# Graph attention layer: attention units in groups of four, and both programs in one block

## What was changed

In periods 1 to 6 the units go in groups of four: scores, 12 slots, scores, 6 slots, scores, 6 slots and the rank step, scores, then the products of all units still open (the four of the group before). The ring of `prob` grows from four to eight places, the new four in the space of `tq`. Takes of projections, loads of x and the rank step of ScalarE and VectorE move to other units. The careful program is no longer in a second block: every engine loads the flag and branches in the one block; VectorE does so ahead of the last three hidden tiles, GpSimd ahead of its last scales and SyncE ahead of the stores, and what comes behind stands in the other arm of the branch.

```diff
+RING = 8
+GROUP = 4
+PIECES = (0, 3 * KT, 9 * KT // 2, 6 * KT)
...
+    def prob_at(u):
+        at = u % RING
+        return mem["prob"][:, at] if at < PR else mem["prob_late"][:, at - PR]
+    def grouped(u):
+        return UNITS <= u < UNITS * LAST
...
     def done_tasks(u):
+        if grouped(u):
+            both = fill[u - u % QT][0]
+            return {2: list(both[:1]), 3: list(both[1:])}.get(u % QT, [])
...
-            if u >= PR:
-                act.wait_ge(pv_ok, u - PR + 1)
-                act.wait_ge(added, add_at[u - PR])
+            if u >= RING:
+                act.wait_ge(pv_ok, u - RING + 1)
+                act.wait_ge(added, add_at[u - RING])
...
+        def project_piece(both, piece):
+            if piece == 0:
+                for task in both:
+                    free_bank(task)
+                    wait_operands(task)
+            for n in range(PIECES[piece], PIECES[piece + 1]):
+                part, k, i = n // (3 * KT), n % (3 * KT) // 3, n % 3
+                if n == 3 * KT:
+                    pe.wait_ge(halves, place[both[-1]] + 1 - first_both + (both[0] != ("V", 0, 0)))
+                both_products(both, part, k, i)
+            if piece == len(PIECES) - 2:
+                for task in reversed(both):
+                    rank_product(task)
...
+        done = 0
         for u in range(0, len(units), 2):
+            if grouped(u):
+                if u % GROUP == 0:
+                    for v in range(u, u + GROUP):
+                        scores(v)
+                        if v < u + GROUP - 1:
+                            project_piece(fill[u][0], v - u)
+                    for v in range(done, u):
+                        products(v)
+                    done = u
+                continue
             scores(u)
...
+    def end_by_flag(eng, name, finish):
+        eng.wait_ge(guard_all, 3)
+        flag = eng.value_load(scr["out_of_range"][0:1, 0:1], min_val=0, max_val=1)
+        with eng.If(flag > 0):
+            if finish:
+                finish()
+            eng.drain().then_inc(fast_end, 1)
+            eng.wait_ge(fast_end, 5)
+            again[name](eng)
+        if finish:
+            with eng.Else():
+                finish()
...
-        with ExitStack() as second, nc.Block() as block:
-            again = attempt(nc, io, scr, regions(second, nc), careful=True)
-            def if_out_of_range(eng, work):
-                flag = eng.value_load(scr["out_of_range"][0:1, 0:1], min_val=0, max_val=1)
-                with eng.If(flag > 0):
-                    work(eng)
```

More of the change, by code:

```diff
@@ L1206, in fast_regions @@
     in_turn([("kst", [P, PAIRS, 2, CH], F32R), ("v", [P, 2, QT, D])], [("w12", [P, WR, 2, 2 * D], F32R)])
-    in_turn([("q", [P, 2, PAIRS, T], F32R), ("tq", [P, 2, KT, T], F32R)], [("hg", [P, 2, H, T], F32R)])
+    with ExitStack() as stack:
+        sb("q", [P, 2, PAIRS, T], F32R, stack=stack)
+        sb("tq", [P, 2, KT, T], F32R, stack=stack)
+    in_turn([("below_late", [P, 2, PAIRS, T]), ("prob_late", [P, RING - PR, 2, T])], [("hg", [P, 2, H, T], F32R)])
     sb("xt", [P, KT, CH])
@@ L1240, in fast_regions, with fast @@
     return mem
-def fast(nc, io, scr, mem):
+def fast(nc, io, scr, mem, again):
+    fast_end = nc.alloc_semaphore("f_fast_end")
     WEIGHTS = "QKV"
@@ L1346, in fast @@
         "f_hi_ok", "f_lo_ok", "up_ok", "gelu_ok", "g_lo_ok", "down_ok"))
-    hx_ok, y_ok, out_ok, out_done, guard_ok, guard_all = (sem(n) for n in (
-        "hx_ok", "y_ok", "out_ok", "out_done", "guard_ok", "guard_all"))
+    y_ok, out_ok, out_done, guard_ok, guard_all = (sem(n) for n in (
+        "y_ok", "out_ok", "out_done", "guard_ok", "guard_all"))
     dve_tasks = [t for t in tasks if t[0] != "V"]
@@ L1425, in x_tiles @@
             return {0: [(1, 0), (1, 1)], 2: [(1, 2), (1, 3)], 10: [(2, 0), (2, 1)], 12: [(2, 2), (2, 3)]}.get(at, [])
-        return [(p + 2, (2, 6, 8, 10).index(at))] if p + 2 < NC and at in (2, 6, 8, 10) else []
+        return [(p + 2, (2, 6, 7, 10).index(at))] if p + 2 < NC and at in (2, 6, 7, 10) else []
     def edge_steps(u):
@@ L1451, in rank_due @@
         p, at = u // UNITS, u % UNITS
-        return [1] if u == 7 else [p + 1] if 0 < p < NC - 1 and at == 0 else []
+        return [1] if u == 7 else [p + 1] if 0 < p < NC - 1 and at == 1 else []
     def sync(sp):
@@ L1577, in sync, with store @@
         out_rows = io["out"].rearrange("(q p) d -> q p d", p=P)
[L1578 to L1581, removed]
+        def store():
+            for q in range(QT):
+                sp.wait_ge(out_ok, q + 1)
+                sp.dma_start(out_rows[q], ht[:, q]).then_inc(out_done, 16)
+            sp.wait_ge(out_done, 16 * QT)
+        end_by_flag(sp, "sync", store)
     def gpsimd(pool):
@@ L1631, in gpsimd, with last_scales @@
                     inverse_std(1, q)
-        for q in range(QT):
-            inverse_std(2, q)
+        def last_scales():
+            for q in range(QT):
+                inverse_std(2, q)
+        end_by_flag(pool, "gpsimd", last_scales)
     def weights_lo(eng, kind, half):
@@ L1724, in take @@
                 c, q = task[1:]
+                if c > 1:
+                    act.wait_ge(pv_ok, UNITS * (c - 2) + UNITS - QT + q + 1)
                 act.activation(v_sb[:, c % 2, q], result, ACT.Copy, scale=x_rstd[:, c % 3, q:q + 1]).then_inc(act_took, 1)
@@ L1819, in scalar @@
             act.wait_ge(scores_ok, 2 * u + 2)
-            act.activation(prob[:, u % PR], score_banks(u)[:], ACT.Exp, bias=top[:, 3, m:m + 1], scale=scale).then_inc(exp_ok, 2)
+            act.activation(prob_at(u), score_banks(u)[:], ACT.Exp, bias=top[:, 3, m:m + 1], scale=scale).then_inc(exp_ok, 2)
             if u == UNITS * LAST:
@@ L1870, in scalar @@
                 split(f + 3)
+        end_by_flag(act, "scalar", None)
     def vector(dve):
@@ L1992, in mask @@
             dve.wait_ge(exp_ok, 2 * u + 2)
-            dve.tensor_tensor(prob[:, u % PR], prob[:, u % PR], edge[:, p % 2, j].unsqueeze(1).broadcast_to([P, 2, T]),
+            dve.tensor_tensor(prob_at(u), prob_at(u), edge[:, p % 2, j].unsqueeze(1).broadcast_to([P, 2, T]),
                               ALU.mult).then_inc(prob_ok, 1)
@@ L2007, in add_probs @@
                 dve.wait_ge(rank_sum_ok, 1)
-                first = prob[:, (u - 1) % PR]
+                first = prob_at(u - 1)
             else:
@@ L2011, in add_probs @@
                 first = sums[:, m]
-            dve.tensor_tensor(sums[:, m], first, prob[:, u % PR], ALU.add).then_inc(added, 1)
+            dve.tensor_tensor(sums[:, m], first, prob_at(u), ALU.add).then_inc(added, 1)
         def inverse_den(q):
@@ L2101, in vector @@
                 mask(u)
-            add_probs(u)
+            if not grouped(u):
+                add_probs(u)
             for task in done_tasks(u):
@@ L2159, in vector, with hidden @@
         take(("H", 3))
-        for f in range(FT):
+        def hidden(f):
             dve.wait_ge(gelu_ok, f + 1)
@@ L2172, in vector @@
                 dve.wait_ge(filled, place["H", q] + 1)
-                dve.tensor_tensor(ht[:, q], ht[:, q], x_own[:, q], ALU.add).then_inc(hx_ok, 1)
+                dve.tensor_tensor(ht[:, q], ht[:, q], x_own[:, q], ALU.add).then_inc(end_rows_ok, 1)
             if f == 10:
@@ L2179, in total @@
             if q == 0:
-                dve.wait_ge(hx_ok, QT)
+                dve.wait_ge(end_rows_ok, 2 * QT)
             dve.tensor_tensor(ht[:, q], attn_bank(q), ht[:, q], ALU.add).then_inc(y_ok, 1)
@@ L2187, in result, with last_rows @@
                               ALU.subtract, ALU.mult).then_inc(out_ok, 1)
[L2189 to L2194, removed]
+        def last_rows():
+            for f in range(FT - 3, FT):
+                hidden(f)
+            for q in range(QT):
+                total(q)
+                if q > 0:
+                    result(q - 1)
+            result(QT - 1)
+        for f in range(FT - 3):
+            hidden(f)
+        end_by_flag(dve, "vector", last_rows)
     def down_count(f, q=QT - 1):
@@ L2261, in project, with both_products @@
                 rank_product(task)
+        def both_products(both, part, k, i):
+            a, b = ((0, 0), (1, 0), (0, 1))[i]
+            for n, task in enumerate(both):
+                x, y = product(task, (UPPER, LOWER)[(n + part) % 2], k, a, b)
+                last = pe.matmul(task_bank(task), x, y, start=((part, k, i) == (0, 0, 0)), stop=False)
+                if (k, i) == (KT - 1, 2) and (part == 0 or task == ("V", 0, 0)):
+                    last.then_inc(halves, 1)
+        def project_piece(both, piece):
[11 more added lines that the diff above has]
+                    rank_product(task)
         def project_both(both, part):
@@ L2271, in project_both @@
             for k in range(KT):
[L2272 to L2277, removed]
+                for i in range(3):
+                    both_products(both, part, k, i)
             if part == 1:
@@ L2340, in products @@
```

(17 more changed lines are left out.)

## The computation

```python
# x: (4096, 512) f32, adj: (4096, 4096) 0/1, D=512, H=8 heads of HD=64
hs = layer_norm(x, ln1_scale, ln1_bias)          # sources
ht = layer_norm(h_target, ln1_scale, ln1_bias)   # targets
q = (ht @ Wq + bq).reshape(T, H, HD) / sqrt(HD)
k = (hs @ Wk + bk).reshape(S, H, HD)
v = (hs @ Wv + bv).reshape(S, H, HD)
logits = einsum('thd,shd->hts', q, k)
logits = where(adj[None] != 0, logits, -1e30)
ctx = einsum('hts,shd->thd', softmax(logits), v).reshape(T, D)
ht = layer_norm(ht + ctx @ Wo + bo, ln2_scale, ln2_bias)
y = ht + gelu(ht @ W1) @ W2
out = layernorm(x + y)
```

## Baseline

| | before |
|---|---|
| time, median of 3 runs | 591.39 us (589.16 to 600.85) |
| time of the profiled execution | 589.18 us |
| its span, slowest core | 586.9 us |
| TensorE matmul busy | 547.1 us, 93% |
| VectorE busy | 463.4 us, 79% |
| ScalarE busy | 313.8 us, 53% |
| chain that ended last | TensorE 79%, VectorE 11%, ScalarE 4%, issue 3% |

### Its profile

How to read it: one execution, slowest core, us unless ns; L and a number is a source line. 1 busy time by engine, 2 the same in 40 slices (tenths; PEclk the granted TensorE clock), 3 DMA queues, 4 the chain that set the end, 5 groups by cost and what they waited for, 6 DMA issues and landing times.

```text
span 586.9 us, 9266 instructions; the slowest of 8 cores (586.0 to 586.9 us)
## 1 busy us (share of the span) xinstructions
PE 547.1 (93%) x3511; PEld 361.0 (62%) x3511; DVE 463.4 (79%) x560; ACT 313.8 (53%) x393; POOL 71.5 (12%) x61
## 2 busy tenths in 40 slices
PE   4798989999999999999999999999999888999991
PEld 1666556656656655665665666666543467888871
DVE  5877788789999989998998999889889895444443
ACT  2575444656555655665566566566589634343320
POOL 2430001001001000100100010000000133443421
PEclk9999999999999999999999999999999999999996
DMA  8943162423223231222323111310053226000002
GB/s 215 284 130 91 3 162 73 92 56 90 20 75 99 29 92 38 91 40 56 102 23 92 37 38 8 104 37 1 2 183 104 73 68 220 0 2 1 0 1 76
DMA packets 35789, 42.67 MB, mean 73 GB/s; under 512 B 17347, under 2 KB 17347, under 8 KB 35738
## 3 DMA queue, kind: packets, MB, share of 16 engines
q1 hardware_dynamic: 35738, 42.01, 27.0%
HBM read 40.72 MB, written 1.11 MB: 71 GB/s over the span
## 4 chain that ended last, share of the span: by engine, by line
PE 79%; DVE 11%; ACT 4%; issue 3%; DMA 0%; ACTq 0%; POOLq 0%; SPq 0%; POOL 0%; DVEq 0%
PE f_w_ps L2275 27%; PE f_acc_ps L2341 15%; PE f_s_ps L2329 15%; PE f_acc_ps L2446 8%; PE f_acc_ps L2456 4%; PE f_w_ps L2257 3%; PE f_s_ps L2456 3%; DVE f_sums L2012 3%; DVE f_prob L1993 3%; ACT f_prob L1820 2%; PE f_w_ps L2248 1%; PE f_acc_ps L2296 1%; DVE f_stats L1879 1%; ACT f_v L1725 1%; PE f_w_ps L2374 1%
## 5 line engine op out<-in xcount | busy, mean ns | idle before, releaser
L1820 ACT ACTIVATE f_prob<-f_s_ps,f_top,f_x_scale 128x1024 f32<-128x1024 f32 x121 | 146.4, 1210 | 121.5 <-PE f_s_ps L2329 100.7
L2275 PE MATMUL f_w_ps<-f_wkv,f_zt 64*128 64x512 f32 x768 | 181.0, 389 | 0.0
L2275 PE MATMUL f_w_ps<-f_zt,f_wkv 64*128 64x512 f32 x720 | 174.8, 388 | 0.0
L1993 DVE TENSOR_TENSOR f_prob<-f_prob,f_edge 128x1024 f32<-128x1024 f32 x120 | 146.6, 1222 | 33.7 <-ACT f_prob L1820 32.9
L2012 DVE TENSOR_TENSOR f_sums<-f_sums,f_prob 128x1024 f32<-128x1024 f32 x120 | 147.0, 1225 | 5.3 <-ACT f_prob L1820 0.8
L2275 PEld LDWEIGHTS f_w_ps<-f_wkv,f_zt 64*128 64x128 f32 x768 | 136.8, 184 | 11.7
L2275 PEld LDWEIGHTS f_w_ps<-f_zt,f_wkv 64*128 64x128 f32 x720 | 132.3, 184 | 16.1 <-DVE f_kst L1970 0.3
L2341 PE MATMUL f_acc_ps<-f_prob,f_v 128*64 128x512 f32 x512 | 124.0, 605 | 0.0
L2329 PE MATMUL f_s_ps<-f_q,f_kst 64*128 64x512 f32 x726 | 111.1, 408 | 7.5 <-ACT f_prob L1820 6.8
L2329 PEld LDWEIGHTS f_s_ps<-f_q,f_kst 64*128 64x128 f32 x726 | 64.7, 184 | 68.0 <-ACT f_prob L1820 29.8
L2341 PEld LDWEIGHTS f_acc_ps<-f_prob,f_v 128*64 128x64 f32 x512 | 31.1, 136 | 59.7 <-issue 54.5
(11 more groups left out here) (138 smaller groups left out, 464.3 us busy)
## 6 DMA issues: line engine op xcount, KB each, us to landing
f_xt<-in_xt SPq DMA_DIRECT2D x32, 256.0 KB, 4.9
f_adj<-in_adj_t SPq DMA_DIRECT2D x16, 512.0 KB, 5.1
f_w_raw<-in_w SPq DMA_DIRECT2D x4, 2048.0 KB, 13.3
f_z<-in_x SPq DMA_DIRECT2D x28, 256.0 KB, 2.8
f_ht<-in_h_target SPq DMA_DIRECT2D x4, 256.0 KB, 5.6
f_sums<-in_Wq SPq DMA_DIRECT2D x2, 512.0 KB, 8.7
f_v<-in_x SPq DMA_DIRECT2D x1, 1024.0 KB, 11.6
f_sums<-in_Wk SPq DMA_DIRECT2D x2, 512.0 KB, 15.8
```

The lines of the kernel that those rows point to most:

```text
L1820: act.activation(prob[:, u % PR], score_banks(u)[:], ACT.Exp, bias=top[:, 3, m:m + 1], scale=scale).then_inc(exp_ok, 2)
L1993: dve.tensor_tensor(prob[:, u % PR], prob[:, u % PR], edge[:, p % 2, j].unsqueeze(1).broadcast_to([P, 2, T]), ALU.mult).then_inc(prob_ok, 1)
L2275: last = pe.matmul(task_bank(task), x, y, start=((part, k, i) == (0, 0, 0)), stop=False)
```

## A guess before measuring

The prediction took TensorE to bound the middle of the kernel. Its terms summed as 591.4 - 12 + 17 - 4 = 592.4 us; it forecast 591 us, range 578 to 602.

## On the chip

Change in run time: -1.5%.

The changed kernel takes 0.985 of the time before, with a 95% interval of 0.980 to 0.990: 581.3 us against 590.0 us, each the mean of the executions compared. Of its four executions two (603.88 and 652.21 us) ran with one die at a lower granted clock; such executions are left out of every comparison here, so the plain median of 592.62 us says nothing of the change. The profiled execution took 581.35 us. The kernel before ran again beside the experiments, at a median of 589.0 us; their ratios are against those runs, and against them the whole change is 0.987.

The account below looks back on a forecast made before the run.

Parts of the forecast that it names:

- One block of products fewer in each group saves 0.50 us, 12 us in all: Middle, TensorE: entering and leaving a block of products costs 0.50 us; one fewer in each of 24 groups saves about 12 us.
- The short pieces don't hide exp, at 0.70 us a group, 17 us in all: Middle: six projection slots (1.40 or 1.64 us) are shorter than exp's 1.80 us; TensorE waits 0.70 us a group, about 17 us.
- The middle loses 5 us net: Middle: 12 us saved on blocks of products against 17 us of waiting for exp, a net loss of some 5 us.
- The end gives 4 us: Behind the last row of work: one block end with its flag load and branch goes, an estimated 4 us of 8.2 us.
- VectorE's branch ahead of the last hidden tiles costs nothing: VectorE, near the end: its branch moves ahead of the last three hidden tiles, where it has idle time; no term in the sum.
- The starting point: Whole kernel: the time before the change from which the sum began, 591.4 us.

## Review

### Why the prediction missed the gain

The prediction said 591 us, in effect no change; the kernel took 581.3 us and is 1.5% faster. That lies in the predicted range of 578 to 602 us and within the 2% that had the highest chance, but near the lower edge, and 11 us under the sum of 592.4 us: the width of the range held it, not the sum. The main cause of the outcome is the end of the program, 5.7 of the 7.4 us by which the span became shorter: the flag loads and the branches over the careful program no longer stand behind the last row of work, but beside work that still runs. With the branch per engine alone and the units left in pairs, the kernel took 0.991 of the time before and ended 2.5 us behind its last row of work instead of 8.2 us; with the groups alone it took 0.998.

- **One block of products fewer in each group saves 0.50 us, 12 us in all.** Nearly right. With half of exp left out, so that no scores wait behind the short pieces, a group takes 12.19 us where four units took 12.63 us before: 0.44 us, 10.6 us in all. The Trainium skill states in "TensorEngine Tiling (Array Packing)", section "Key Properties", that changing the tiling mode drains TensorE. The trace is in line with it: on the way from 64-row scores to 128-row products the weight loads idle 0.35 us, on the way back 0.81 us, while within the products they idle 0.28 us. How much of this is the drain no run separates.
- **The short pieces don't hide exp, at 0.70 us a group, 17 us in all.** The mechanism was right, the term mis-sized: half of exp left out shortens a group by 0.48 us, 11.5 us over 24 such groups (10.4 us were measured, as a wait for K in period 1 took part of it). The waits are as long as forecast (0.48 and 0.23 us of idle weight loads), but the six loads of scores that start behind a wait take 0.53 us, not 0.64; 0.11 us comes back twice.
- **The middle loses 5 us net.** This step failed: the last row of work came 1.7 us earlier. The two terms above nearly cancel (11.5 - 10.6 = 0.9 us lost), and that is most of the miss in the middle. What was not seen is a wait once in each of periods 1 to 5, where ScalarE's takes of x, K and V pushed exp behind the products and TensorE stood 0.66 us more. In the changed kernel, with its longer block of products and the V take behind exp, it is gone: 3.3 us. With the branch per engine alone, units in pairs, it is still there. A single wait for K in the changed kernel, about 0.5 us, takes some of that back. The prediction rested on rows of ordinary pairs, and these five were outside them.
- **The end gives 4 us.** Right in kind, too small: 5.7 us. The flag load and the branch had been priced together as one block end, from no row of their own. The rows of the kernel before show 1 us for the loads, and then 3.5 us on ScalarE and VectorE and 4.5 us on TensorE until the next instruction.
- **VectorE's branch ahead of the last hidden tiles costs nothing.** Right: VectorE's wait for ScalarE behind it is 3.43 us, as long as at the same place in the kernel before, without a branch. With the branches of VectorE, GpSimd and SyncE put behind their last work the kernel took 582.9 us, 1.6 us more.
- **The starting point.** The sum began at the median of 591.4 us, while its rows came from an execution of 589.2 us; 2 us of the miss are that.

Together, and in span: 10.6 us saved, 11.5 us given back, 3.3 us from the five waits, about 0.5 us lost to the wait for K, 5.7 us from the end make 7.6 us, and 7.4 us were measured.

That the branch's time is instruction fetch is argued, not isolated: in the 5.5 us around it in the kernel before, the DMA engines moved 7 packets, all of instructions. The Trainium skill states it as a rule in "Runtime: NRT & Kernel Launch", section "Instruction fetch mechanics": "Branching breaks sequential prefetch." The traces are in line with it in both kernels, with 4.53 and 3.66 us for TensorE's branch. GpSimd, which has 61 busy instructions in the program that ran against 393 on ScalarE and 560 on VectorE, got over its branch in 0.5 us. That fits too, if the skipped program is as short there; but no run changed how far an engine's branch goes.

### What to carry to other kernels

Look behind the last row of work: time there has no busy engine, but the flag load, the branch and the drain of each engine are listed by source line, and a program that must be skipped cost little here once the engines skipped it while VectorE still worked. Before interleaving pieces between dependent steps, compare each piece with the whole way round (here 1.21 us of exp and 0.6 us to its start against pieces of 1.4 us): a saving of 0.44 us in a group was returned by pieces too short by as much. And search a trace for the rare long waits as well as for the ordinary row: the five that went away here were worth 3.3 us, while the ordinary groups together lost 0.9 us.

### What the runs showed of the hardware that was not expected

- A compare-and-branch reads 45 to 72 ns on four engines and 3.4 to 4.5 us on TensorE; on ScalarE and VectorE the same cost stands in no row, only as a gap of 2.4 to 4 us ahead of the next instruction, over all cores and runs. Where GpSimd's and SyncE's next instruction did not wait, it came within 0.5 us.
- Six weight loads behind a wait take 0.53 us and in a running stream 0.64 us, so the idle time read from weight loads overstated here what a wait costs: 0.71 us of idle was worth 0.48 us of time.
- Halving exp's columns took it from 1.21 to 0.78 us, not to half.
